# The mask of the last attention copied into the score banks by ScalarE and VectorE

## What was changed

For six of the eight groups of the last attention (the last three "mx", and three of four "ex") the mask is copied from SBUF into the group's PSUM banks, with the table SEED_ENGINE naming the engine for each of the two streams, and the scores are accumulated onto it; the identity matmul stays in the first "mx" and in the second "ex" group. The copies are phases of the schedule of their own, "seed". KEEP_UP gets ten more matmuls in this attention, and in "mx" and "ex" they go to the first output bank instead of a ring bank.

```diff
--- before.py
+++ after.py
@@ -122,8 +122,16 @@
     def pv(blk, *streams):
         return [("pv", a, blk, streams)]
 
-
-    if ctx:
+    def seeds(*phs):
+        return [("seed", ph) for ph in phs]
+
+
+    if a == 2:
+        scores = seeds(("mx", a, 1), ("mx", a, 2)) + maxima(0, 1) + [("negmax", a, 0)] + seeds(("mx", a, 3)) + maxima(2) + [("mt", a, 0)]
+        scores += seeds(("ex", a, 0, 0)) + maxima(3) + [("negmax", a, 1)] + ex(0, 0, 1) + [("mt", a, 1)]
+        scores += seeds(("ex", a, 1, 0), ("ex", a, 1, 1)) + ex(1, 0, 1) + pv(0, 0, 1)
+        scores += [("o_t", a, 0)] + pv(1, 0, 1) + [("ot", a, 0)]
+    elif ctx:
         scores = maxima(0, 1) + [("negmax", a, 0)] + values + maxima(2) + [("mt", a, 0)] + maxima(3)
         scores += [("negmax", a, 1)] + ex(0, 0, 1) + [("mt", a, 1)] + ex(1, 0, 1) + pv(0, 0, 1)
         scores += [("o_t", a, 0)] + pv(1, 0, 1) + [("ot", a, 0)]
@@ -206,6 +214,16 @@
             "qk": [(0, 0, S, at["bq"]), (1, S, wide, at["bk"])]}[ph[0]]
 
 
+SEED_ENGINE = {("mx", 2, 1): ("act", "act"), ("mx", 2, 2): ("act", "act"), ("mx", 2, 3): ("act", "act"),
+               ("ex", 2, 0, 0): ("act", "dve"), ("ex", 2, 1, 0): ("dve", "dve"), ("ex", 2, 1, 1): ("dve", "dve")}
+
+
+def seed_count(ph, s):
+
+    order = list(SEED_ENGINE)
+    return sum(SEED_ENGINE[p][s] == SEED_ENGINE[ph][s] for p in order[:order.index(ph) + 1])
+
+
 JOBS = [[], []]
 JOB_OF = {}
 BLOCK_OF = {}
@@ -226,14 +244,14 @@
     ('ao_t', 0): (4, 0), ('z_t', 1): (13, 0), ('qk', 1): (8, 0), 
     ('ot', 1, 1): (4, 0), ('ao_t', 1): (5, 0), ('z_t', 2): (13, 0), ('ffn1', 0): (7, 0),
     ('k', 2): (2, 0), ('ks', 2, 0): (4, 0), ('z_fp8',): (10, 0), ('ffn8',): (11, 0), ('z_t', 5): (28, 0), ('q', 2): (5, 0),
-    ('mt', 2, 0): (2, 0), ('mt', 2, 1): (3, 0), ('ot', 2, 0): (1, 0),
+    ('mt', 2, 0): (3, 0), ('mx', 2, 3): (2, 0), ('ex', 2, 0, 0): (3, 0), ('mt', 2, 1): (4, 0), ('ex', 2, 1, 0): (3, 0), ('ot', 2, 0): (1, 0),
     ('ot', 2, 1): (3, 0), ('ao_t', 2): (5, 0), ('z_t', 6): (13, 0), ('router',): (1, 0),
 }
 
 SIGNALS = ("stored", "bank_full", "dve_read", "act_read", "dve_step", "act_step", "pool_step", "hi_ready",
            "var_ready", "z_ready", "resid_ready", "x_biased", "negmax_ready", "pv_done", "o_full", "o_read_0", "o_read_1",
            "fp16_ready", "feat_rounded", "feat_split", "gelu_split", "logits_ready", "expl_ready", "weights_ready",
-           "wt_full", "wt_copied", "bias_full")
+           "wt_full", "wt_copied", "bias_full", "act_seed", "dve_seed")
 
 
 class Counter:
@@ -417,6 +435,14 @@
 
         def split_cols(i, base=0):
             return slice(base + i * SPLIT_COLS, base + (i + 1) * SPLIT_COLS)
+
+        def seed_parts(ph, b):
+
+            if ph[0] == "mx":
+                return (b[:, 0:2 * TT * NKP].rearrange("p (t h k) -> p t h k", t=TT, h=2),
+                        bias_qk[:, :, :].bitcast(F32).unsqueeze(2).to_broadcast([P, TT, 2, NKP]))
+            return (b[0:NK, :].rearrange("p (h q) -> p h q", h=2),
+                    bias_kq[:, :].bitcast(F32).unsqueeze(1).to_broadcast([NK, 2, S]))
 
         def tile(s):
             return slice(s * P, (s + 1) * P)
@@ -569,6 +595,16 @@
 
                     a_.activation(sel_max[:, :, :], const[:, K_MAX:K_MAX + 2].unsqueeze(2).to_broadcast([P, 2, P]), ACT.Copy).then_inc(sel_ready, 1)
                     eng.wait_ge(col_in, 16)
+                elif name == "seed":
+
+                    job = JOB_OF[ph[1]]
+                    eng.wait_ge(bias_ready, 1)
+                    for s in STREAMS:
+                        if SEED_ENGINE[ph[1]][s] == "act":
+                            reader, count = JOBS[s][job - RING]
+                            eng.wait_ge(sems[f"{reader}_read"][s], count)
+                            dst, src = seed_parts(ph[1], bank[s][job % RING])
+                            a_.activation(dst, src, ACT.Copy).then_inc(c.counted("act_seed", s), 1)
                 elif name == "z_t":
                     n, s = ph[1], 0
                     if c.news("bank_full", s, JOB_OF[ph] + 1):
@@ -832,6 +868,15 @@
                     b = bank[s][JOB_OF[ph] % RING]
                     bias = ATT[ph[1]]["bv"] + s
                     v.tensor_scalar(ao[:, s, :], b[:, 0:S], col[:, bias:bias + 1], None, ALU.add).then_inc(c.counted("dve_read", s), 1)
+                elif name == "seed":
+
+                    job = JOB_OF[ph[1]]
+                    for s in STREAMS:
+                        if SEED_ENGINE[ph[1]][s] == "dve":
+                            reader, count = JOBS[s][job - RING]
+                            eng.wait_ge(sems[f"{reader}_read"][s], count)
+                            dst, src = seed_parts(ph[1], bank[s][job % RING])
+                            v.tensor_copy(dst, src).then_inc(c.counted("dve_seed", s), 1)
                 elif name == "x_add":
                     eng.wait_ge(rstd_ready, rstd_count(3, 0))
                     for s in STREAMS:
@@ -1091,6 +1136,10 @@
                 for _ in range(KEEP_UP.get(ph, (0, 0))[s]):
                     mm(b[:, 0:2 * P], busy[:, 0:P], busy[:, :], start=True, stop=True)
 
+            def seeded(s, ph):
+                if ph in SEED_ENGINE:
+                    eng.wait_ge(sems[SEED_ENGINE[ph][s] + "_seed"][s], seed_count(ph, s))
+
             def features(n):
 
                 for s in STREAMS:
@@ -1118,7 +1167,7 @@
             eng.wait_ge(preset, PRESET_BUSY)
             for ph in SCHEDULE:
                 name = ph[0]
-                if name in ("ctx", "q", "k", "qk", "ks", "qs", "ex", "oproj", "ffn1", "expert"):
+                if name in ("ctx", "q", "k", "qk", "ks", "qs", "oproj", "ffn1", "expert"):
                     keep_up(0, ph, free(0, ph))
                 if name == "ctx":
                     eng.wait_ge(ctx_in_sem, 16)
@@ -1204,12 +1253,14 @@
                     i = j if ATT[a]["ctx"] else j // 2
                     ks = ("ks", a, 0 if ATT[a]["ctx"] else i)
                     for s in STREAMS:
-                        keep_up(s, ph, free(s, ph))
+                        keep_up(s, ph, obank[0] if a == 2 else free(s, ph))
+                        free(s, ph)
+                        seeded(s, ph)
                         if c.unread(s, ks):
                             eng.wait_ge(*c.reader(s, ks))
                         if c.unread(s, ("qs", a, i)):
                             eng.wait_ge(*c.reader(s, ("qs", a, i)))
-                    if a == 2:
+                    if a == 2 and ph not in SEED_ENGINE:
 
                         for s in STREAMS:
                             mm(free(s, ph)[:, 0:2 * TT * NKP], ident_r[:, :], bias_qk[:, :, :].unsqueeze(2).to_broadcast([P, TT, 2, NKP]),
@@ -1241,9 +1292,12 @@
                     kt = ATT[a]["kt"]
                     np_ = P if kt == 2 else NK
                     t, j = blk % kt, blk // kt
+                    if a == 2:
+                        keep_up(0, ph, obank[0])
                     for s in STREAMS:
                         free(s, ph)
-                    if a == 2:
+                        seeded(s, ph)
+                    if a == 2 and ph not in SEED_ENGINE:
 
                         for s in STREAMS:
                             mm(free(s, ph)[0:np_, :], ident_r[0:NK, 0:NK], bias_kq[:, :].unsqueeze(1).to_broadcast([NK, 2, S]),
```

## The program it belongs to

```python
q = split_heads(queries @ Wq + bq)
k = split_heads(keys @ Wk + bk)
v = split_heads(values @ Wv + bv)
scores = jnp.einsum('bhqd,bhkd->bhqk', q, k) * SCALE
scores = jnp.where(mask[None, None, :, :], scores, jnp.finfo(scores.dtype).min)
probs = jax.nn.softmax(scores, axis=-1)
ctx = jnp.einsum('bhqk,bhkd->bhqd', probs, v)
```

## The kernel as it stood

| | before |
|---|---|
| time, median of 3 runs | 142.13 us (142.1 to 142.25) |
| time of the profiled execution | 142.29 us |
| span of the profiled core | 140.3 us |
| TensorE busy | 128.9 us, 92% |
| VectorE busy | 84.2 us, 60% |
| ScalarE busy | 61.9 us, 44% |
| GpSimd busy | 44.2 us, 31% |

### Profiler output for the unedited kernel

One profiled execution on the slowest core, in us unless ns is written; L12 is line 12 of the kernel. 1 busy time (PEld: TensorE's weight loads), 2 busy tenths in 40 slices (PEclk: granted clock), 3 DMA queues, 4 the chain that ended last, 5 costly groups with the idle time before them and its releaser, 6 DMA issues. The chain is left out here.

```text
span 140.3 us, 2678 instructions; the slowest of 8 cores (138.2 to 140.3 us)
## 1 busy us (share of the span) xinstructions
PE 128.9 (92%) x1012; PEld 106.2 (76%) x1012; DVE 84.2 (60%) x280; ACT 61.9 (44%) x141; POOL 44.2 (31%) x64
## 2 busy tenths in 40 slices
PE   6879989999979789999999997999999999999990
PEld 6759966587868666668799997998786668787760
DVE  2637384546225997824759999254287225779653
ACT  4343538587267258855427411693502661130100
POOL 8400740008999000000830002606000998340000
PEclk9999999999999999999999998699999999999999
DMA  4799998700000693000000000000000000000002
GB/s 111 163 369 253 345 342 272 266 12 0 0 0 0 177 327 100 5 0 0 0 5 0 0 0 2 5 0 0 0 0 5 2 0 0 0 5 0 0 0 75
DMA packets 3888, 9.96 MB, mean 71 GB/s; under 512 B 1231, under 2 KB 2212, under 8 KB 3236
## 3 DMA queue, kind: packets, MB, share of 16 engines
q1 hardware_dynamic: 3732, 9.78, 22.2%
q10 hardware_dynamic: 144, 0.02, 0.2%
HBM read 9.53 MB, written 0.26 MB: 70 GB/s over the span
## 5 line engine op out<-in xcount | busy, mean ns | idle before, releaser
L1092 PE MATMUL ring<-busy 128*128 128x256 f32 x178 | 29.8, 310 | 1.1 <-POOL busy L470 1.1
L1092 PEld LDWEIGHTS ring<-busy 128*128 128x128 f32 x178 | 25.1, 206 | 2.6 <-issue 1.2
L646 ACT ACTIVATE probs<-ring 77x512 f32<-77x512 f32 (+1 forms) x32 | 16.9, 594 | 6.5 <-PE ring L1262 6.4
L492 POOL TENSOR_TENSOR rstd<-ve,half_neg 128x1 f32<-128x1 f32 x6 | 3.3, 555 | 35.8 <-DVE ve L778 35.8
L507 POOL TENSOR_TENSOR w_lo<-w,w_hi 128x512 fp32r<-128x512 f32 x8 | 9.9, 1277 | 11.0 <-DVE mpad L902 11.0
L884 DVE TENSOR_REDUCE mxv<-ring 128x2 f32<-128x512 f32 x16 | 10.0, 685 | 3.4 <-PE ring L1227 3.4
L1196 PE MATMUL ring<-q_lo,sel 128*128 128x256 f32 (+1 forms) x48 | 9.7, 300 | 1.3 <-DVE q_lo L858 1.3
L603 ACT ACTIVATE q_hi<-ring,col 128x256 fp32r<-128x256 f32 (+1 forms) x12 | 4.9, 424 | 12.7 <-PE ring L1102 12.4
L858 DVE SCALAR_TENSOR_TENSOR q_lo<-ring,col,q_hi 128x256 fp32r<-128x256 f32 (+1 forms) x12 | 4.8, 418 | 8.8 <-ACT q_hi L603 8.7
L536 POOL TENSOR_TENSOR w_lo<-w,w_hi 128x512 fp32r<-128x512 f32 x8 | 9.9, 1282 | 0.0
L1191 PE MATMUL ring<-q_hi,sel 128*128 128x256 f32 (+1 forms) x48 | 9.4, 292 | 0.2 <-ACT q_hi L603 0.2
(11 more groups left out here) (189 smaller groups left out, 282.4 us busy)
## 6 DMA issues: line engine op xcount, KB each, us to landing
w<-in_weights SPq DMA_DIRECT2D x4, 1024.0 KB, 11.3
w<-in_weights SPq DMA_DIRECT2D x6, 256.0 KB, 8.8
w<-in_weights SPq DMA_DIRECT2D x2, 768.0 KB, 13.8
row<-in_rows SPq DMA_DIRECT2D x1, 1408.0 KB, 10.6
X<-in_x SPq DMA_DIRECT2D x1, 256.0 KB, 3.0
w_raw<-in_w_t SPq DMA_DIRECT2D x1, 256.0 KB
out<-X SPq DMA_DIRECT2D x2, 128.0 KB, 1.8
ctx_raw<-in_ctx SPq DMA_DIRECT2D x1, 77.0 KB
```

Source lines behind the costliest of these rows:

```text
L646: a_.activation(probs[s][0:np_, 2 * (gb % 2) + row_half(s, ph[3]), :], b[0:np_, :], ACT.Exp, scale=QSCALE).then_inc(c.counted("act_read", ...
L1092: mm(b[:, 0:2 * P], busy[:, 0:P], busy[:, :], start=True, stop=True)
```

## Measured

New time over old: 1.025, so slower.

The change makes the kernel slower: 145.83 us (median of 5 executions) against 142.25 us for the kernel before beside it, a ratio of 1.025 (95% interval 1.021 to 1.029), some 3.5 us. The execution whose profile is read here took 145.1 us; it is left out of the ratio, because the cores of one die took over 1% longer than those of the other, and it is read core by core.

What follows compares the result with a forecast made beforehand. TensorE was taken to bound the kernel through the last attention's scores, with VectorE the next limit. The last group's exponential, 0.45 us later, delays all that follows: 142.6 us forecast, range 141.6 to 143.4 us.

Steps and rivals of the forecast that it cites:

- Little of the removed matmul work reaches the end: Last attention's scores: of 3.75 us of TensorE work removed, little reaches the end, because VectorE's reductions become the next limit.
- a head start of 0.6 us: Last attention: VectorE's second copy of maxima, at 110.47 us before, starts 0.6 us earlier and ends near 110.6.
- The four copies behind that copy of maxima are the new wait: VectorE's queue, last two score groups: four mask copies follow the second copy of maxima, done at 112.8 us.
- An estimate of 0.55 us each: VectorE's mask copies for the last two score groups: 0.55 us assumed for each 512-wide copy from SBUF to PSUM.
- The bracket of 422 to 686 ns: VectorE's last four mask copies: the loss is 0.2 us at 422 ns a copy, 1.0 us at 686 ns.
- The last group is 0.45 us later, and everything after it is moved by that: Last score group: first exponential starts near 113.55 us instead of 113.11, 0.45 us later, and all that follows depends on it.
- The way to a faster kernel that the prediction named: Last attention: copies cost 0.4 us, first four groups pass on over 1 us, end near 141.5 us; chance of faster 0.27.

## Review

### Why the prediction was right on the side and wrong on the size

The main cause of the 2.5% is the idle time of TensorE ahead of the last two groups of scores, where it waits for VectorE's four mask copies (1.03 us, net of what the removed matmuls save), and the half clock that follows it (3.14 us in six of eight cores). Forecast was a time of 142.6 us, measured one of 145.83. Together the two parts are 4.17 us in such a core, more than the metric moved: the slowest cores of the kernel before lose some 1.7 us to a fall of the clock at an earlier place, which no core of the profiled execution after has. With these two groups put back on the matmul, the other four still on copies, and a code load moved out of the last stores' way, the kernel took 141.97 us, 0.999 times before; with these two groups alone on copies it took 146.91 us, 1.034 times before.

- **Little of the removed matmul work reaches the end: right, and less than forecast.** The prediction gave a head start of 0.6 us out of 3.75 us of TensorE work, since VectorE's chain of reductions sets the pace of the first groups. VectorE's copy of the second set of maxima, the last step ahead of its mask copies, came 0.33 us earlier. VectorE's reductions there stand with 0.1 us of idle time and their last step ended 0.38 us earlier; the copy of maxima then waited 2.05 us (1.99 before) for transposes in TensorE's queue, behind seven matmuls on a constant tile that the change adds. No run shows what it would be without these.
- **The four copies behind that copy of maxima are the new wait: right, a size was off.** An estimate of 0.55 us each stood for SBUF to PSUM, 2.2 us for four; the four took 2.46 us, and they began 0.2 us later than forecast. The bracket of 422 to 686 ns held, at its upper end: each copy lasted 683 ns, and the next one started after 593 ns. The Trainium skill's page "VectorE: DVE Perf Modes" says under "Why PSUM operands drop a tier" that a PSUM operand keeps fp32 off the double rate; the trace agrees, 683 ns into PSUM for 422 ns between SBUF tiles, both 512 wide.
- **The last group is 0.45 us later, and everything after it is moved by that: the step that failed.** As a shift it was 1.03 us, from the first mask matmul to the first matmul with probabilities (11.83 for 10.80 us); 0.2 us of the difference is the later start of the copies and 0.26 us their length. The larger error is that the sum had the wait as a shift alone and put the clock behind it at nothing. TensorE, gapless from 109 to 113 us before, is busy 2 of these 4 us now, and on six of eight cores the granted clock was 0.50 to 0.51 in the next 4 us, which costs 3.14 us on such a core (13.94 for 10.80 us from the first matmul with probabilities to the experts). With matmuls on a constant tile put into the same waits, and the copies as late as ever, no core had that fall, and the kernel took 143.53 us, 0.9% over before, instead of 2.5%. The Trainium skill's page "TensorE: Matmul & The Clock Gate" names two levels, 1.2 and 2.4 GHz, under "What's actually happening"; the rows agree with 0.50 and 1.00.
- **The slowest core takes the worse draw.** A core in which the clock falls is some 3 us longer, and the metric is the slowest of eight. In the profiled execution after, two cores of eight escaped and the time was no better for it.
- **The way to a faster kernel that the prediction named did not come:** the copies did not cost 0.4 us each, and the first four groups did not pass on over 1 us of the removed matmuls, but 0.33 us.

What stays open is why, with the same idle time (1.95 us busy of 4 in core 1 as in core 7), the clock falls in some cores and not in others. No run here tells.

### What to carry to other kernels

Before work is taken from an engine that runs without gaps, ask what it will wait for then and put the wait at two prices: as a shift, and with the clock that the engine may lose behind it. A copy that takes the place of a matmul has to be ready when its turn comes in TensorE's queue; here four stood behind another copy in one queue and took 2.46 us. When an experiment that should be faster isn't, compare the time from the last store's issue to the end of the span before its main part is blamed.

### What the runs showed of the hardware

- Behind a wait of 1.55 and one of 0.50 us, close together, TensorE's granted clock was halved for some 7 us on six of eight cores; with the same stretch filled by matmuls on a constant tile it stayed at 1.00 on all eight.
- The kernel before has such a fall too, elsewhere: five of its eight cores had a granted clock of 0.57 to 0.65 from 86 to 90 us, and spans of 140.0 to 140.3 us for 138.2 to 138.7 in the other three. Some 1.7 us of its time are that.
- An 8,192-byte packet of code that meets the packets of the last stores stretched them by 0.8 us (1.77 for 1.01 us from the first packet's start to the last one's end). Eight waits more in VectorE's program, none of which held anything up, moved that load ahead of the stores and took 1.0 us off the kernel: a few instructions can move a kernel by that much through the time of a code load alone.
